# A two-layer graph network on one core: another order of the work before the first turn

### What does this kernel compute?

```python
h = max(layernorm(x), 0)
x = x + gnn0(h)
h = max(layernorm(x), 0)
x = x + gnn1(h)

def gnn0(h):
    att = (h @ W1.T + b1) @ (h @ W2.T + b2).T / 28
    dia_att = softmax(where(adj == 0, NEG, att))
    prior_att = softmax(where(adj == 0, NEG, 2*adj + 4*adj))
    fusion_att = softmax(where(adj == 0, NEG, dia_att * prior_att))
    g_x1 = fusion_att @ h @ W3.T + b3
    no_self_att = softmax(where(adj == 1, NEG, att))
    g_x2 = no_self_att @ g_x1 @ W4.T + b4
    return g_x1 + g_x2

def gnn1(h):   # deg, rdeg: sums of adj and adj.T
    ctx = adj @ (h @ Wadj.T + badj) / max(deg, 1)
    ctx = ctx + adj.T @ (h @ Wrev.T + brev) / max(rdeg, 1) + h @ Wself.T + bself
    rel = (adj * E[1]) @ Wr.T + br * deg + (adj.T * E[41]) @ Wrr.T + brr * rdeg
    return ctx + rel
```

### Which lines change?

Only the beginning and turn 1 are edited; turns 2 to 16 keep their code. `load` of the first x goes ahead of the W1/W2 loads. W34 gets PSUM banks 4, 6 and 7 (before: 0, 1 and 4), so its product needs none of G's banks. b3, b4, the relation columns and the bias rows are laid out on the host and come padded; TensorE adds b4 and b3 with a product against `ones`, and the rows with one against `id32`, and ScalarE copies the sums out, where VectorE added and copied before. The score work of the first turn (the three t products and the score product) comes in one piece on TensorE, ahead of W34. On VectorE the remainders of W34T and W3T come after those of the attention weights. The splits of Wadj, Wrev and Wself, and the rows of `rank`, move from the beginning into turn 1. The waits ahead of the first yz product are placed between the yz products. A small ScalarE instruction is put ahead of the first norm, and GpSimd's later constants come behind its first rstd. The definitions of `absmax`, `largest`, `at_least_tiny`, `powers`, `low_product`, `low_weight`, `high_product` and `high_weight` are moved up unchanged, and are left out here, as are the declarations.

```diff
         G_bank = [bank[k][:, 0:D] for k in (0, 1, 2)]
-        W34_bank = [bank[k][:, 0:D] for k in (0, 1, 4)]
-        bias_bank = bank[7][:, 0:D]
-        rows_bank = bank[6][0:64, 0:D]
+        W34_bank = [bank[k][:, 0:D] for k in (4, 6, 7)]
+        bias_bank = bank[2][:, 0:D]
+        rows_bank = bank[5][0:64, 0:D]
...
+            load(Turn(0, 0))
             for c in range(C):
                 sp.dma_start(w12s[:, c], w12[c]).then_inc(w12_in[c], 16)
-                if c == 0:
-                    load(Turn(0, 0))
-            sp.dma_start(col[:], cols).then_inc(col_in, 16)
+            sp.dma_start(b1c[:], cols).then_inc(col_in, 16)
             load_adj(Turn(0, 0))
             load_lay(Turn(0, 0))
-            for k in range(3):
-                sp.dma_start((W4T, W3n, W3s)[k], w34[k]).then_inc(w34_in[k], 16)
-            for to, v in ((bias0, b3), (b4bc, b4)):
-                sp.dma_start(to[:], v.rearrange("(a d) -> a d", a=1).broadcast_to([P, D])).then_inc(bias_in, 16)
...
+            for k in range(2):
+                sp.dma_start((W4T, W3n)[k], w34[k]).then_inc(w34_in[k], 16)
             load(Turn(0, 1))
             for k in range(3):
                 sp.dma_start(w1s[:, k], w1[k]).then_inc(w1_in[k], 16)
-            sp.dma_start(WrTs[:], wr).then_inc(r_in, 16)
-            sp.dma_start(rows_b[:], rows_in).then_inc(r_in, 16)
+            sp.dma_start(W3s, w34[2]).then_inc(w34_in[2], 16)
+            for to, v in ((b3m, b3), (b34, b4)):
+                sp.dma_start(to[:], v).then_inc(b3_in, 16)
+            for to, v in ((WrTs, wr), (relL, rel), (rows_b, rows_in)):
+                sp.dma_start(to[:], v).then_inc(r_in, 16)
...
             pool.wait_ge(consts_ready, 1)
             norm0(Turn(0, 0))
+            rest_of_constants()
+            join_hT(Turn(0, 0))
             low_h(Turn(0, 0))
-            join_hT(Turn(0, 0))
             norm0(Turn(0, 1))
-            pool.wait_ge(v_bias, 2)
+            low_h(Turn(0, 1))
+            pool.wait_ge(s_bias, 1)
             add_bias(Turn(0, 0))
-            low_h(Turn(0, 1))
             turns(pool, turn, turn)
...
@@ -598,6 +608,10 @@
                 if more:
                     cast_adj(n)
                     copy_tT(n, 0)
+                if isinstance(t.it, int) and t.index == 0:
+                    act.wait_ge(v_scale[2], 4)
+                    for k, name in enumerate(("WadjT", "WrevT", "WselfT")):
+                        high_weight(name, w1s[:, k], w1_in[k], 2 + k, s_W1_hi)
...
             first = Turn(0, 0)
+            act.wait_ge(consts_ready, 1)
+            nc.scalar.activation(table[:], minus_half[:, 0:1], ACT.Copy)
             norm0(first)
+            copy_hT(first)
             act.wait_ge(v_scale[0], 4)
             high_product("G", G_bank, G_full, 0, s_G_hi)
-            copy_hT(first)
+            high_h(first)
             cast_adj(first)
-            high_h(first)
             act.wait_ge(v_tb, 1)
-            for c in range(C):
-                copy_tT(first, c)
+            copy_tT(first, 0)
             act.wait_ge(v_cols, 4)
             copy_drow(first)
+            copy_tT(first, 1)
+            copy_tT(first, 2)
+            norm0(Turn(0, 1))
             copy_scores(first)
+            high_h(Turn(0, 1))
+            exp_scores(first)
             act.wait_ge(v_scale[1], 6)
             high_weight("W3T", W3s, w34_in[2], 1, s_W3_hi)
-            exp_scores(first)
-            high_product("W34T", W34_bank, W34_full, 1, s_W34_hi, (0,))
             exp_fusion(first)
-            high_product("W34T", W34_bank, W34_full, 1, s_W34_hi, (1, 2))
-            norm0(Turn(0, 1))
+            high_product("W34T", W34_bank, W34_full, 1, s_W34_hi)
+            act.wait_ge(bias_full, 1)
+            nc.scalar.activation(bias0[:], bias_bank, ACT.Copy).then_inc(s_bias, 1)
+            act.wait_ge(rows_full, 1)
+            nc.scalar.activation(rows[:], rows_bank, ACT.Copy).then_inc(s_rows, 1)
             copy_fT(first)
-            high_h(Turn(0, 1))
             copy_af(first)
-            act.wait_ge(v_scale[2], 4)
-            for k, name in enumerate(("WadjT", "WrevT", "WselfT")):
-                high_weight(name, w1s[:, k], w1_in[k], 2 + k, s_W1_hi)
             turns(act, turn, turn)
...
@@ -854,6 +912,11 @@
                     split_yz(t, k)
                 if more:
                     masks(n)
+                start = isinstance(t.it, int) and t.index == 0
+                if start:
+                    down_scales()
+                    mean_scales(t)
+                    low_weight("WadjT", w1s[:, 0], 2, (s_W1_hi, 1), v_W1_lo)
                 residual0(t, 0)
                 norm1_shift(t, 0)
...
                     degrees(n)
+                if start:
+                    low_weight("WrevT", w1s[:, 1], 3, (s_W1_hi, 2), v_W1_lo)
                 residual0(t, 3)
...
                     norm0_stats(m)
                 split_h2(t, 3)
+                if start:
+                    rank_rows()
+                    low_weight("WselfT", w1s[:, 2], 4, (s_W1_hi, 3), v_W1_lo)
                 for k in range(C):
...
             first = Turn(0, 0)
+            norm0_stats(first)
             dve.wait_ge(w12_in[0], 16)
             absmax(mx12[:, :, 0], w12s[:, 0], AX.X, v_absmax)
-            norm0_stats(first)
+            norm0_shift(first)
             for c in range(1, C):
                 dve.wait_ge(w12_in[c], 16)
                 absmax(mx12[:, :, c], w12s[:, c], AX.X, v_absmax)
             dve.wait_ge(v_absmax, C)
             dve.wait_ge(mx_zeros, 1)
             nc.vector.tensor_reduce(mx[:, 0, 0:2], mx12[:], AX.X, ALU.max).then_inc(v_mx, 1)
-            norm0_shift(first)
             dve.wait_ge(ident_ready, 2)
+            largest(0)
...
+            powers(0, 2, slice(0, 1))
+            for c in range(C):
+                split_hT(first, c)
+            low_product("G", G_bank, 0, s_G_hi, v_G_lo)
+            dve.wait_ge(b1W2_full, 1)
+            nc.vector.tensor_scalar(tb[:], b1W2_bank, H_SCALE, None, ALU.mult).then_inc(v_tb, 1)
...
-            dve.wait_ge(col_in, 16)
-            nc.vector.tensor_copy(b3m[:], b3c.unsqueeze(2).broadcast_to([P, C, P])).then_inc(v_b3m, 1)
-            dve.wait_ge(consts_ready, 2)
-            for k in range(2):
-                nc.vector.tensor_copy(relL[:, k, k:k + LO + 1:LO],
-                                      relE[:, k:k + 1].broadcast_to([P, 2])).then_inc(v_relL, 1)
             masks(first)
             degrees(first)
+            edge_rows(first)
+            norm0_stats(Turn(0, 1))
             for k, raw in ((0, W3n), (1, W4T)):
                 dve.wait_ge(w34_in[1 - k], 16)
                 absmax(mx[:, 1, k:k + 1], raw, AX.XY, v_mx)
+            norm0_shift(Turn(0, 1))
+            dve.wait_ge(consts_ready, 2)
+            shift_scores(first)
             largest(1)
-            shift_scores(first)
+            weights(first)
+            off_edge_weights(first)
             at_least_tiny(1)
...
             nc.vector.tensor_scalar(down[:, 1:2], pow2[:, 1:2], 1.0 / H_SCALE, None, ALU.mult).then_inc(v_scale[1], 1)
-            edge_rows(first)
-            norm0_stats(Turn(0, 1))
-            weights(first)
-            off_edge_weights(first)
-            low_weight("W3T", W3s, 1, (s_W3_hi, 1), v_W3_lo)
-            dve.wait_ge(bias_in, 32)
-            nc.vector.tensor_tensor(bias0[:], bias0[:], b4bc[:], ALU.add).then_inc(v_bias, 1)
             fusion(first)
-            dve.wait_ge(bias_full, 1)
-            dve.wait_ge(v_bias, 1)
-            nc.vector.tensor_tensor(bias0[:], bias_bank, bias0[:], ALU.add).then_inc(v_bias, 1)
-            norm0_shift(Turn(0, 1))
-            low_product("W34T", W34_bank, 1, s_W34_hi, v_W34_lo)
             for k in range(3):
                 dve.wait_ge(w1_in[k], 16)
                 absmax(mx[:, 2, k:k + 1], w1s[:, k], AX.XY, v_mx)
-            dve.wait_ge(r_in, 32)
-            dve.wait_ge(rows_full, 1)
-            nc.vector.tensor_tensor(rows[:], rows_bank, rows_b[:], ALU.add).then_inc(v_rows, 1)
             split_fa(first, J_FT, s_fT_hi, slice(0, P), v_fT_lo)
             largest(2)
+            split_fa(first, J_AT, s_af_hi, slice(P, 2 * P), v_af_lo)
+            low_product("W34T", W34_bank, 1, s_W34_hi, v_W34_lo)
+            low_weight("W3T", W3s, 1, (s_W3_hi, 1), v_W3_lo)
             at_least_tiny(2)
             nc.vector.tensor_scalar(bound[:, 2:5], mall[:, 2, 0:3], W_TOP, None, ALU.mult).then_inc(v_scale[2], 1)
             powers(2, 2, slice(2, 5))
-            split_fa(first, J_AT, s_af_hi, slice(P, 2 * P), v_af_lo)
-            dve.wait_ge(v_scale[2], 4)
-            nc.vector.tensor_scalar(down[:, 2:5], pow2[:, 2:5], 1.0 / H_SCALE, None, ALU.mult).then_inc(v_scale[2], 1)
-            nc.vector.tensor_scalar(hup[:], up[:, 4:5], H_SCALE, None, ALU.mult).then_inc(v_scale[2], 1)
-            dve.wait_ge(v_rows, 1)
-            dve.wait_ge(v_scale[2], 6)
```

(179 more changed lines are left out.)

32 lines of the change are left out of this document (6 added, 26 removed).

### What does the profiler show before the change?

One profiled execution on the slowest core, in us unless ns is written; L12 is line 12 of the kernel. 1 busy time (PEld: TensorE's weight loads), 2 busy tenths in 40 slices (PEclk: granted clock), 3 DMA queues, 4 the chain that ended last, 5 costly groups with the idle time before them and its releaser, 6 DMA issues.

```text
span 829.0 us, 15049 instructions
## 1 busy us (share of the span) xinstructions
PE 764.4 (92%) x5285; PEld 489.7 (59%) x5285; DVE 649.4 (78%) x1498; ACT 366.9 (44%) x606; POOL 246.1 (30%) x225
## 2 busy tenths in 40 slices
PE   6849899999999999999999999999999999999978
PEld 3535566665666566566666665565666556666645
DVE  5788878878797887878788787978878796977754
ACT  4354436343543634354363535446353534535230
POOL 1333423332342324224242422324143232413010
PEclk9959999999999999999999999999999999999979
DMA  9535473645436374543637354453835445353131
GB/s 313 148 58 123 66 175 77 154 96 108 123 85 162 76 166 95 109 117 80 154 76 178 87 107 120 82 146 76 190 76 117 111 90 138 76 115 77 40 76 39
DMA packets 157084, 93.28 MB, mean 113 GB/s; under 512 B 102209, under 2 KB 151681, under 8 KB 157057
## 3 DMA queue, kind: packets, MB, share of 16 engines
q1 hardware_dynamic: 157056, 92.93, 48.4%
HBM read 30.77 MB, written 12.58 MB: 52 GB/s over the span
## 4 chain that ended last, share of the span: by engine, by line
issue 37%; POOL 20%; PE 17%; DMA 14%; SPq 5%; DVE 5%; ACT 1%; POOLq 0%; DVEq 0%; ACTq 0%
PE bank L1036 16%; DMA hTp<-hn 11%; POOL x L467 7%; POOL rstd L451 5%; POOL hn L460 5%; POOL hT L477 3%; SPq L384 3%; SPq L383 2%; DMA h2Tp<-h2n 1%; DMA xin<-in_x 1%; DVE st L677 1%; DVE yz_lo L845 0%; DVE x L732 0%; DMA h_parts<-h2n 0%; DVE st L735 0%
## 5 line engine op out<-in xcount | busy, mean ns | idle before, releaser
L451 POOL TENSOR_TENSOR rstd<-ve,minus_half 128x1 f32<-128x1 f32 (+1 forms) x80 | 67.7, 847 | 294.4 <-DVE ve L740 237.6
L1036 PE MATMUL bank<-WselfT_hi,h2Tp 128*128 128x384 f16 x384 | 106.0, 331 | 0.0
L553 ACT ACTIVATE h2n<-x,nmr,rstd 128x384 f16<-128x384 f32 x64 | 45.2, 707 | 130.6 <-DVE nmr L745 129.5
L477 POOL TENSOR_TENSOR hT<-hTp 128x512 f32<-128x512 f16 x48 | 54.1, 1155 | 158.5 <-DMA hTp<-hn 158.5
L1036 PE MATMUL bank<-hTp,G_hi 128*128 128x512 f16 x288 | 85.7, 379 | 1.5 <-DMA hTp<-hn 1.5
L460 POOL TENSOR_TENSOR hn<-h,hn 128x1536 f16<-128x1536 f32 x16 | 50.3, 3141 | 94.4 <-ACT hn L524 94.4
L467 POOL TENSOR_TENSOR x<-xin,bias 128x384 f32<-128x384 f32 x64 | 71.5, 1145 | 5.4 <-DVE bias L995 5.4
L614 ACT ACTIVATE yz_hi<-bank 128x512 f16<-128x512 f32 x96 | 50.1, 593 | 45.6 <-PE bank L1036 45.5
L732 DVE SCALAR_TENSOR_TENSOR x<-bank,down,x 128x384 f32<-128x384 f32 x64 | 39.3, 614 | 37.3 <-PE bank L1036 37.3
L837 DVE SCALAR_TENSOR_TENSOR yz_lo<-bank,yz_hi 128x512 f16<-128x512 f32 x96 | 58.9, 683 | 9.6 <-ACT yz_hi L596 9.6
L845 DVE SCALAR_TENSOR_TENSOR yz_lo<-bank,yz_hi 128x512 f16<-128x512 f32 x96 | 60.2, 682 | 7.8 <-ACT yz_hi L614 7.6
(11 more groups left out here) (164 smaller groups left out, 1803.8 us busy)
## 6 DMA issues: line engine op xcount, KB each, us to landing
xin<-in_x SPq DMA_DIRECT2D x16, 768.0 KB, 4.6
h_parts<-hn SPq DMA_DIRECT2D x64, 192.0 KB, 3.8
h_parts<-h2n SPq DMA_DIRECT2D x128, 96.0 KB, 2.3
out<-x SPq DMA_DIRECT2D x64, 192.0 KB, 2.0
adj_l<-in_adj_lay SPq DMA_DIRECT2D x32, 256.0 KB, 3.9
adj_n<-in_adj_nat SPq DMA_DIRECT2D x16, 256.0 KB, 3.9
w1s<-in_w SPq DMA_DIRECT2D x3, 576.0 KB, 13.7
x<-in_w SPq DMA_DIRECT2D x3, 384.0 KB, 6.8
```

The source lines that it names most:

```text
L451: nc.gpsimd.tensor_tensor(rstd[:, ln, part], ve[:, ln, part], minus_half[:, part], ALU.pow).then_inc(signal, 1)
L477: nc.gpsimd.tensor_tensor(hT[:, c].rearrange("p (t w) -> p t w", t=TILES), hTp[:, :, 0, c], hTp[:, :, 1, c], ALU.add).then_inc(g_hT, 1)
L553: nc.scalar.activation(h2n[:, i, 0], x1[:, t.par, i], ACT.Relu, bias=nmr[:, 1, i:i + 1], scale=rstd[:, 1, i:i + 1]).then_inc(s_h2_hi, 1)
L1036: last = nc.tensor.matmul(to, lhsT, rhs, start=(k == 0), stop=(k == len(products) - 1))
```

### What were the times without the change?

| | before |
|---|---|
| time, median of 3 runs | 830.16 us (828.2 to 830.72) |
| the profiled execution's own time | 830.91 us |
| its span in the trace | 829.0 us |
| mean granted TensorE clock | 0.979 |
| busy: TensorE (PE) | 764.4 us, 92% |
| busy: VectorE (DVE) | 649.4 us, 78% |
| busy: ScalarE (ACT) | 366.9 us, 44% |
| busy: GpSimd (POOL) | 246.1 us, 30% |

### What was expected?

Ahead of x1 one chain through VectorE was taken to bound the kernel, from x1 on TensorE. 7 us gained at yz minus 1.5 in turn 1 gave 830.16 - 5.5 = 824.7, with a small extra 824.3 us, range 819.5 to 828.5.

### Did it help?

The edit hardly moved the run time (+0.23%).

| | before | changed |
|---|---|---|
| time, median of 20 runs each | 830.96 us (828.20 to 832.33) | 832.31 us (830.53 to 833.94) |
| ratio to before | | 1.0023, 95% interval 1.0012 to 1.0033 |
| the profiled execution's own time | 830.91 us | 832.51 us |
| its span in the trace | 829.0 us | 830.7 us |
| mean granted TensorE clock | 0.979 | 0.986 |

The kernel became slower by about 1.4 us. The busy times hardly differ (TensorE 765.8 us now, VectorE 649.3 us), so the answer lies in when things start. Four marks, read from the timelines of TensorE and VectorE, cut each trace into stages: the end of Fn (the fused attention weights of the first graphs), the first yz product, the first x1 product, and the transpose of the next Fn, with which the main part of turn 1 ends. What follows that last mark takes the same time in both, so the whole change of the span comes before it.

The account below looks back on a forecast made before the run.

Parts of the forecast that it names:

- TensorE is full from x1 on, the change acts ahead of it: Whole kernel: from x1 TensorE is nearly full with nothing to gain; the change acts before it, later turns unchanged.
- The first yz product (attention times h) starts 7 us earlier: Ahead of x1: yz, at 58.34 us before, was to start about 7 us earlier, at 51.3.
- Fn ends about 2 us earlier: VectorE chain ahead of yz: Fn, ending at 44.79 us before, was counted about 2 us earlier.
- that delay, as about 2 us: Start of kernel: loading x first delays the first G products by about 2 us, most of it hidden.
- The transpose of Fn comes directly behind it: Between Fn and yz: the transpose, at 46.96 us before, was to follow Fn directly, without waiting for the W34 remainder.
- A wait inside yz eats nothing: Inside yz: waiting for the W34 and W3T remainders by itself costs nothing, since they end at about 54.5 us.
- a small gain: Turn 2's transposed h is no longer the last to arrive: a little more, taking 824.7 to 824.3 us.
- Turn 1 gives back 1.5 us of the work moved into it: Turn 1: of the added VectorE and ScalarE work ahead of its first normalised tiles, 1.5 us reach TensorE.
- The 9.8 us of added work: Turn 1: about 6 us more of VectorE and 3.8 of ScalarE ahead of its first normalised tiles.
- The strongest way to the other side: Turn 1 splits delay normalisation, TensorE waits some 5 us, late G eats 2 more: 830.5 us; slower overall given 0.06.

### Why was the prediction wrong?

It forecast 824.3 us, about 6 us less than before; measured were 832.31 against 830.96, slower by 0.23% (interval 0.12% to 0.33%). Two costs of the new order are the main cause of the outcome. Ahead of turn 1 two VectorE operations stand still under GpSimd's 3.1 us remainders of h (`hn`): with only these two remainders started at other moments, the first fused attention weights, Fn, ended at 44.56 instead of 49.01 us, and the ratio to before fell from 1.0023 to 0.9963. In turn 1 the WselfT remainder and the rank rows stand ahead of the splits of the neighbour sums: with only their place changed, the stretch from the first x1 product to the next transpose of Fn went from 41.93 to 38.49 us (before: 38.41), and the ratio from 1.0023 to 0.9996. Together these are 0.0087 of the 0.0094 between the forecast ratio and the measured one. With both mended, the W34 products in one piece and x loaded second, the kernel took 823.26 us, 0.83% less than before.

- *TensorE is full from x1 on, the change acts ahead of it.* Right, except for turn 1: the part behind it took 724.1 us before and after.
- *The first yz product (attention times h) starts 7 us earlier.* This term of the sum failed: it started at 58.42 us, before at 58.34. It had two parts. The stretch from Fn to yz did get shorter, 13.55 us before and 9.41 after, where about 8.5 had been assumed. Fn was to end 2 us earlier and ended 4.2 us later.
- *Fn ends about 2 us earlier.* This is the step that failed, by 6.2 us. The prediction counted VectorE work removed from the chain and took every operation at its undisturbed length. It had read a 2.21 us diag in the trace of before as a duration and not as a sign: the same operation takes 0.29 us elsewhere, and there it lay under a GpSimd remainder. With the remainders gated, 4.45 us came back. Half of that was the stalled score shift (2.94 us, then 0.69). The other half was the stalled mask operation (3.06 us, then 0.29). It delays the norm of the second graphs, and the change puts that norm ahead of the copy of the scores on ScalarE, which the prediction did not weigh: the score product ended at 33.5 us, its copy began at 35.47. Another 1.5 us at Fn are due to x loaded first, which delayed G; the prediction named that delay, as about 2 us, and then called it mostly hidden. Putting x second moved Fn by 1.5 us.
- *The transpose of Fn comes directly behind it.* It did not: TensorE was still at the W34 and bias products, and the transpose started 4.0 us behind Fn. This cost little. With the W34 products in one piece it started 3.7 us earlier, and yz at 58.37 us.
- *A wait inside yz eats nothing.* TensorE waited 1.43 us there, for largest values that VectorE read out behind the W34 and W3 remainders. From the first yz to the first x1 product it still took 6.22 us instead of 8.14, and that is where the 1.84 us at x1 come from: the yz products took 1.7 us less at full clock (see the last section), which the forecast had not counted, and a wait of 1.48 us for the transposed h of the second graphs was gone, which it had named as a small gain.
- *Turn 1 gives back 1.5 us of the work moved into it.* That it gives back was right, the size and the path wrong: 3.5 us. The 9.8 us of added work were weighed as a sum ahead of the first normalised tiles. But 3.5 us of it stand behind all of these, directly ahead of splits that TensorE awaits; moving just that part gave 3.4 us back.
- *The strongest way to the other side* was named as late splits in turn 1 (5 us) and a late G (2 us), with 830.5 us. Both happened in part, but this gave too little: the collisions were missing.

The Trainium skill, SBUF — State Buffer, section "Who interferes with whom", says that VectorE and GpSimd share one pair of ports, that one of them blocks fully for a whole instruction, and that tensor_scalar and operations with two SBUF inputs are among those that can meet it, tensor_reduce not. The traces agree: the mask operation (tensor_scalar) took 3.06 us beside `hn` and 0.29 without it, the shift (two SBUF inputs) 2.94 and 0.69, while the three reductions took 3.87 us with `hn` beside them and 3.86 us without.

What stays open: how much of the last 1 to 2 us in any of these comparisons is the order of the work and how much the clock (last section), also in turn 1, where 1.8 of the 3.4 us were product time at half clock behind the long wait; what x in second place is worth by itself; what the norm of the second graphs costs ahead of the score copy, at most the 1.95 us between product and copy; and why the transposed h2 is awaited for 2.1 to 2.5 us in three of the kernels. None of these was tried further.

### What carries over to other kernels?

When instructions are reordered, look for VectorE operations between SBUF tiles that will newly lie beside a long GpSimd operation: one that is much longer than its twins and ends with a GpSimd row, or just behind it, is to be suspected of being a stall. Start the GpSimd operation at a moment when VectorE works on reductions; that cost two waits here and gave 4.45 us on the chain. A stall ahead of a wait is not free by that alone: follow what the stalled engine owes to others, here the norm that ScalarE did ahead of the score copy. Work moved into a busy turn should be placed behind the split or copy that TensorE awaits next; that place was worth 3.4 us here.

### What did the hardware show that was not expected?

TensorE's granted clock differs between these kernels at the same work, and in some of them took part of a gain away. Windows of TensorE only, of before, of the changed kernel and of the one with GpSimd gated (us, PE busy, granted clock, DMA share, GB/s):

```profile
58.00:62.00 4.00, 3.65 (x35) 0.50 1.15 170
```

```profile
58.00:62.00 4.00, 2.15 (x36) 1.00 0.36 135
```

```profile
54.00:58.00 4.00, 3.79 (x37) 0.50 1.09 183
58.00:62.00 4.00, 4.00 (x27) 0.83 0.54 184
```

The yz products ran at half clock (0.50, that is 1.2 of 2.4 GHz) before, after some 18 us with little TensorE work, and at full clock in the changed kernel, where the W34 and bias products filled 44 to 54 us. That filling alone is not what decides: with the WselfT remainder later, and with x second, the same products filled the same stretch, and the yz products yet ran at 0.50 from their start. From the first yz to the first x1 product it took 8.14 us before (with a wait of 1.48 for the transposed h in it), 6.22 changed (with a wait of 1.43 in it) and 7.54 gated, so 1.3 us of the 4.8 us that gating won at yz were lost again. The opposite was seen at the first t products of the changed kernel: the clock fell to 0.50 near 18.85 us, just behind 18 one-column products and ahead of 2.2 us of idle time, and was 0.50 until about 25.7 us, where it had been 1.00 before the change. Those slow products did not delay Fn there, as the norm ahead of the score copy ended later than they did. The Trainium skill, TensorE: Matmul & The Clock Gate, section "What's actually happening", says that the default is the lower of two levels and that activity releases it, at a point that depends on the moment; the two levels in these rows agree, and which one is the default no run here shows.
